# Products that nobody reads, on TensorE in the first round of attention

### Which function is being tuned?

```python
q, k, v = (heads(hidden_states @ W.T + b) for W, b in ...)
exp_k = jnp.concatenate([kb[:, :, 1:-3], kb[:, :, 2:-2], kb[:, :, 3:-1]], axis=3)
inner = jnp.einsum('bhlqd,bhlkd->bhlqk', mq, exp_k) * scale
first_band = jnp.einsum('bhlqd,bhkd->bhlqk', mq, kb[:, :, 0]) * scale
last_band = jnp.einsum('bhlqd,bhkd->bhlqk', mq, kb[:, :, -1]) * scale
aw = jax.nn.softmax(jnp.concatenate([first_band, inner, last_band], axis=-1), axis=-1)
...
last_ctx = attend(qb[:, :, -1], k, v)[:, :, None]
```

### What was edited?

Inside the TensorE program of `attend`, a function issues n products of the 128x128 identity with itself (4-byte floats) into `g_ps`. It is called with 36 ahead of the first wait, with 1 behind each maxima of the LEAD steps, and with 1 behind each maxima of the steps that have no scores.

```diff
+            def idle_products(n):
+
+                for _ in range(n):
+                    nc.tensor.matmul(g_ps[:, 0, :], ident[:, :], ident[:, :], start=True, stop=True)
+
+            idle_products(36)
             pe.wait_ge(padded, 2)
             for n in range(LEAD):
                 for part in range(len(M[n])):
                     maxima(0, n, part)
+                    idle_products(1)
             last = None
             for p, e, i in steps():
                 ms = maxima_of(p, i)
                 for part in range(4):
                     if ms is not None and part < len(M[ms[1]]):
                         maxima(*ms, part)
+                        if e is None:
+                            idle_products(1)
                     if e is not None and part < 3:
                         scores(e, i, part)
```

### What did one profiled run look like?

The page is one execution under the profiler, slowest core; times in us unless marked ns, Lnnn a source line. Parts: engine busy times, 40 slices in busy tenths (PEclk is TensorE's granted clock), DMA queues, the critical chain, the costliest instruction groups (busy, mean ns, idle before and its releaser), DMA issues. The chain is left out here.

```text
span 1993.0 us, 34683 instructions
## 1 busy us (share of the span) xinstructions
PE 1702.8 (85%) x12738; PEld 1374.2 (69%) x12738; DVE 1202.6 (60%) x2634; ACT 879.8 (44%) x1734; POOL 631.8 (32%) x636
## 2 busy tenths in 40 slices
PE   5749999999999359789999949959996399999991
PEld 4624766666666238767888825549995399999991
DVE  4657677767771466746555548756674655556543
ACT  3300566667668035344333336644442044444433
POOL 1340022201112336547777613223330113323111
PEclk9965799999999559999999979989998599999996
DMA  5795133333310573013444331010114213433214
GB/s 188 259 168 70 33 73 76 87 80 70 78 40 14 175 273 129 26 57 65 72 72 72 55 130 64 1 45 22 43 43 153 58 20 95 130 95 93 78 14 170
DMA packets 141796, 173.77 MB, mean 87 GB/s; under 512 B 72298, under 2 KB 108608, under 8 KB 141632
## 3 DMA queue, kind: packets, MB, share of 16 engines
q1 hardware_dynamic: 102400, 116.06, 19.3%
q0 software_dynamic: 32128, 51.82, 12.4%
q10 hardware_dynamic: 7104, 3.67, 1.2%
HBM read 109.20 MB, written 65.54 MB: 88 GB/s over the span
## 5 line engine op out<-in xcount | busy, mean ns | idle before, releaser
L583 DVE TENSOR_REDUCE att_neg_max<-att_m_ps 128x1 f32<-128x320 f32 x496 | 234.6, 486 | 131.0 <-PE att_m_ps L410 123.2
L410 PE MATMUL att_m_ps<-att_k,att_q 96*128 96x384 f32 x496 | 229.9, 475 | 28.2 <-DMA att_k<-qk 21.0
L1754 PE MATMUL silu_h_ps<-silu_xT,silu_w_part 128*128 128x320 f32 x1536 | 237.2, 313 | 1.2 <-DVE silu_xT L1850 0.9
L1754 PEld LDWEIGHTS silu_h_ps<-silu_xT,silu_w_part 128*128 128x128 f32 x1536 | 227.5, 189 | 2.4 <-DVE silu_xT L1850 1.3
L410 PEld LDWEIGHTS att_m_ps<-att_k,att_q 96*128 96x128 f32 x496 | 103.9, 209 | 137.1 <-DVE att_neg_max L583 87.2
L1719 POOL DMA_INDIRECT summed<-silu_y,all_table x40 | 63.8, 1594 | 256.6 <-DVE silu_y L1890 149.9
L548 ACT ACTIVATE att_prob_f<-att_b_ps 128x1024 f32<-128x1024 f32 x64 | 65.5, 1023 | 172.3 <-PE att_b_ps L434 172.3
L1480 POOL DMA_INDIRECT part<-gelu_y,all_table x72 | 118.6, 1648 | 60.1 <-DVE gelu_y L1601 48.9
L1766 PE MATMUL silu_y_ps<-silu_w_part,silu_h_part 128*128 128x256 f32 x960 | 116.5, 283 | 2.2 <-DVE silu_w_part L1866 2.2
L1766 PEld LDWEIGHTS silu_y_ps<-silu_w_part,silu_h_part 128*128 128x128 f32 x960 | 115.9, 192 | 2.5 <-DVE silu_w_part L1866 2.5
L1509 PE MATMUL gelu_h_ps<-gelu_wu_part,gelu_xT 128*128 x402 | 110.1, 409 | 2.7 <-DVE gelu_wu_part L1608 2.5
(11 more groups left out here) (315 smaller groups left out, 3961.0 us busy)
## 6 DMA issues: line engine op xcount, KB each, us to landing
experts_w<-in_dram SPq DMA_DIRECT2D x24, 1024.0 KB
qk<-qkv_part POOLq DMA_DIRECT2D x32, 512.0 KB, 3.4
att_k<-qk SPq DMA_DIRECT2D x192, 64.0 KB, 2.3
att_q<-qk SPq DMA_DIRECT2D x168, 64.0 KB, 3.1
v<-qkv_v POOLq DMA_DIRECT2D x8, 544.0 KB, 4.9
att_v<-v SPq DMA_DIRECT2D x8, 544.0 KB, 4.3
qkv_x<-in_dram SPq DMA_DIRECT2D x8, 512.0 KB, 5.9
merge_c<-context SPq DMA_DIRECT2D x8, 512.0 KB, 5.2
```

The lines of the kernel that those rows point to most:

```text
L410: nc.tensor.matmul(bank[:, 0:2 * LOCAL].rearrange("p (a n) -> p a n", a=2), q[b][0:MROW, x, :], local_and_global(b, x), start=True, stop=T ...
L583: ins = nc.vector.tensor_reduce(neg_max[p % 2][:, x:x + 1], m_ps[u % 2][:, 0:LOCAL + 2 * BLK], AX.X, ALU.max, negate=True)
L1754: mm = nc.tensor.matmul(h_ps[u % 2][a][:, :], w12_part[f % RING][wp][:, a, k, :], xT[s][xp][:, k, rows], start=(i == 0), stop=(i == 3 * KD ...
```

### How long did it take before?

| | us |
|---|---|
| median of 3 runs (lowest, highest) | 1995.65 (1995.03, 1996.01) |
| the profiled execution, its time | 1994.81 |
| its span in the trace | 1993.0 |
| TensorE matmul busy | 1702.8 (85%) |
| VectorE busy | 1202.6 (60%) |
| ScalarE busy | 879.8 (44%) |
| attention's first load issued | 117.15 |
| first and last fold product (one per pair) | 226.3 and 620.1 |

### What was predicted before the run?

At TensorE's low clock the first round has gaps on TensorE and VectorE, and TensorE bounds the second. Savings of 9.5 + 1 + 6 less 0.5 make 16 us: 1979.5 us, range 1973 to 1990.

### Faster or slower?

New time over old: 0.9903, so faster.

The changed kernel took 1977.36 us (median of 4 runs, 1975.96 to 1978.74) against 1995.83 us for the kernel before on the same chips (1995.03 to 1997.31). The ratio is 0.9903, with a 95% interval of 0.989 to 0.9916: 18.5 us faster.

A forecast was written before the change was run, and what follows sets the result against it.

The forecast's parts named there:

- The second round: Attention's second round, first wide exponential to fold product: 22.5 us at the high clock against 32.0, 9.5 us saved.
- The first round: Attention's first round: VectorE becomes the bound, and 6 us of its 12.5 us idle are taken back.
- 1 more in the few steps: Steps ahead of the second round's first wide exponential: about 1 us saved.
- a late end of the 36: Products ahead of the first load: their late end takes 0.5 us off the gain.
- The 36 products: Begun near 117 us ahead of the first load: end about 128 us if the clock rises after 6 us, otherwise 132.
- then the clock holds: After the rise, the clock stays high because one filler per maxima leaves TensorE no long gap; no separate size.
- The rival: Clock isn't lifted; the 36 end late and fillers overfill the maxima's gaps: about 2016 us; slower given 0.11.
- 4 for a late start: If the clock isn't lifted, the 36 ahead of the first load end 4 us late.
- 0.2 for each of 85 maxima: If the clock isn't lifted, each of some 85 maxima has 0.2 us too much TensorE work for its gap, 17 us.
- The sum: Whole kernel: 9.5 + 1 + 6 less 0.5 gives 16 us saved, to 1979.5 us; faster given 0.85.

### Why was the prediction right, and where a step of it was off?

The main cause of the 18.5 us is TensorE's clock. Without the change the first round of attention, which has only the products whose results VectorE reduces to maxima, ran at a granted clock of 0.50 (1.2 GHz), and so did the second until 226 us, though it fills TensorE. One full product (a filler) behind each maxima product lifted the clock to 1.00 (2.4 GHz) within the first round. Two marks measure the rest: ScalarE's first exponential of 1024 columns, early in the second round, and the first fold product, where that round's pair of heads is finished. With the fillers alone, without the 36 products ahead of the loads, the kernel took 1977.31 us, ratio 0.9904, against 0.9903 for the whole change; with the 36 alone it took 1997.62, ratio 1.0003.

- **The second round** was forecast to gain 9.5 us from its first wide exponential to its fold product, by the length of the same steps one round later at the high clock (22.5 us instead of 32.0). It took 21.5, a gain of 10.5. Taking the price of a clock level from a row at the other level came within 1 us.
- **The first round** was forecast to gain 6 us, and 1 more in the few steps from there to the first wide exponential, less 0.5 for a late end of the 36. The first exponential came at 187.3 us instead of 194.3: 7.0 earlier, although the first maxima began 1.1 us later, so the steps between took 8.1 us less. The late start isn't the 36: they had ended 2.2 us before, and without them the first maxima began at 129.7 us too, as their load came later in these runs. The mechanism was the one named: product latency fell from 0.66 to 0.42 us, VectorE became the bound (19 reduces in ten us instead of 16, 9.16 us busy; between 155 and 175 us none of them waited for a product), and the waits for keys remained, 2.2 us each, with one of 1.3 us for queries beside them.
- **The 36 products** were forecast to lift the clock after 6 us and end near 128 us. They ended at 127.8, and there luck had a part: the clock rose after 3.7 us already, and each product took more than was priced, 0.22 us instead of 0.2 at the high clock and 0.43 instead of 0.4 at the low one. What failed is the sentence that "then the clock holds, because one filler per maxima leaves no long gap". It fell twice, about 131.7 to 135.1 us and 138.5 to 141.9. TensorE had stood still ahead of each fall, 2.2 us for the first load and 2.2 us more for the second part of the keys; both times it was busy again when the clock fell. That the standing still is the cause isn't shown: with the 36 alone TensorE waited only 0.7 us, worked through a few maxima and lost the clock at 132.7 all the same. So what the 36 bought was lost within some 4 us of their end. The forecast put no separate price on them, which hid that they bring nothing that can be measured: 0.9903 with them, 0.9904 without.
- **The rival**, that the clock isn't lifted and the fillers only cost, was a real danger for another filler. With every product cut to 16 moving columns, the count and the places unchanged, the clock stayed at 0.50 until 241.8 us and the kernel took 2007.76 us, ratio 1.0048. I had priced that side at 2016 us, 4 for a late start and 0.2 for each of 85 maxima. In this run the narrow products took as long as full ones do at the low clock: the first maxima began 3.3 us late, maxima with a filler followed each other every 0.75 us instead of about 0.63, and the first exponential came 9.5 us late. So the price per maxima was too high, and not for narrow products alone: with the fillers alone, while the clock was still at 0.50, full ones and their maxima followed each other every 0.75 us as well (starts at 138.10 and 138.85 us). A whole round of full products at the low clock wasn't run.
- **The sum** was 16 us, to 1979.5. The trace shows 17.5 at the last fold product, of which 1.4 are gone again at the end (span 16.1 shorter); the medians of all runs differ by 18.5. The lead is still 17.8 us at 804 us of the kernel before, and 16.0 at 866, behind the routing that follows attention; why it shrinks there stays open.

On the filler's width: the Trainium skill, "TensorE: Matmul & The Clock Gate", section "What's actually happening", says that "the default state is throttled, and activity releases the throttle". The rise 4 us after the first filler, when these stand only in the last ten steps of the first round (173.98 to 177.9 us), agrees. The same section speaks of how busy the engine has been. If the profile's busy time is taken for that, the measurement differs: in the kernel with 16-column fillers TensorE was busy 10.00 us of 10 at a clock of 0.50, stretch after stretch. The edit between that kernel and the lifted one is the number of streamed columns alone; how full the records look doesn't tell the two apart.

How the two rounds share the gain was shown by leaving the 36 out and delaying the fillers to step 14 of the first round's 24: 1984.36 us, 12.7 less than before on that chip (0.9938), with the second round's 32.0 us cut to 21.5 as in the whole change. Here lifting the clock at the end of a slow stage paid for the next stage as well.

### What carries over to other kernels?

Look at the granted clock of each stretch before counting what a change there saves, and take the other level's price from a place where the same steps ran at it. Where TensorE at the low clock waits in short gaps for another engine, full-width products in the gaps are worth a try: here they lifted the clock for that stage and for the dense one behind it. Place them among the work, up to the stage's end: the burst ahead of the wait left only some 2 to 4 us of work at the high clock before it fell. And try a filler at its full width: with 16 columns it took as long at the low clock and lifted nothing.

### What did the runs show of the hardware?

- A busy TensorE can stay at the low clock. The second round of the kernel before is dense from 195 us on, and its clock rose only at 226; what in its mix of products kept the clock down wasn't tested and stays open. Likewise, in the run with 16-column products, maxima and fillers together filled the engine for 72.00 us of 72, from 132 to 204 us, with no rise; it came at 241.8.
- The fall can come late. In the changed kernel TensorE stood still from 127.8 to 129.9 us at a clock of 1.00, worked again, and lost the clock at 131.7, while it was working. It can also come within the wait: with the fillers alone the engine stopped at 135.0 and the clock fell at 136.7, before work went on at 137.2.
- A plain 4-byte product of 128x128 by 128 columns is two records with a weight load each. Of the 36 in a row, records started 0.213 us apart at the low clock and 0.111 at the high one, so a product took 0.43 us and 0.22 us. With 16 columns instead of 128, records again started 0.213 us apart at the low clock: the narrow product was no cheaper. The engine's weight loads filled that stretch (4.00 us busy of 4), which suggests that they set the pace; it wasn't tested.
